# Attention with a routed expert layer: rotary halves projected once, values in paired slots, the gate folded into the output weights, ranking by the eight-largest instruction

**Profiler page.** The page is one execution under the profiler, slowest core; times in us unless marked ns, Lnnn a source line. Parts: engine busy times, 40 slices in busy tenths (PEclk is TensorE's granted clock), DMA queues, the critical chain, the costliest instruction groups (busy, mean ns, idle before and its releaser), DMA issues. The chain is left out here.

```text
span 1133.8 us, 30113 instructions
## 1 busy us (share of the span) xinstructions
PE 937.4 (83%) x10021; PEld 779.6 (69%) x10144; DVE 781.1 (69%) x1946; ACT 690.0 (61%) x1683; POOL 755.7 (67%) x839
## 2 busy tenths in 40 slices
PE   2579999999999999999999999883289999999300
PEld 1357777777777777777777777662189999999300
DVE  5587999999999999999999999742431111111286
ACT  1256656666666666566666565560377777777376
POOL 5665566776677667766776676335167777778475
PEclk9799999999999999999999999995599999999755
DMA  1554654565456536645654564411752323321465
GB/s 54 130 105 99 127 118 96 127 134 118 95 134 134 110 105 134 130 105 113 136 126 98 123 134 112 90 38 44 212 143 80 85 80 84 83 81 57 118 180 173
DMA packets 141315, 125.89 MB, mean 111 GB/s; under 512 B 13312, under 2 KB 109840, under 8 KB 141168
## 3 DMA queue, kind: packets, MB, share of 16 engines
q1 hardware_dynamic: 130064, 102.84, 39.5%
q0 software_dynamic: 8640, 17.97, 5.3%
q10 hardware_dynamic: 2464, 3.18, 1.0%
HBM read 32.23 MB, written 24.31 MB: 50 GB/s over the span
## 5 line engine op out<-in xcount | busy, mean ns | idle before, releaser
L542 ACT ACTIVATE p<-ps_exp 128x512 f32<-128x512 f32 x384 | 230.5, 602 | 189.6 <-PE ps_exp L984 123.2
L674 DVE TENSOR_REDUCE row_max<-ps_max 128x2 f32<-128x512 f32 x256 | 175.0, 684 | 31.8 <-PE ps_max L961 28.3
L398 POOL TENSOR_TENSOR rope_sum<-rope_cos,rope_sin 128x512 f32<-128x512 f32 x128 | 164.1, 1282 | 10.6 <-DVE rope_sin L718 10.4
L1289 POOL DMA_INDIRECT y_dram<-ys,xs x142 | 138.6, 976 | 47.7 <-issue 42.7
L1450 DVE TENSOR_TENSOR ys<-ps_y,b_sb 128x256 f32<-128x256 f32 x71 | 30.1, 424 | 196.9 <-PE ps_y L1523 195.8
L446 POOL DMA_INDIRECT xs_dram<-x,row_no x128 | 129.1, 1008 | 32.7 <-issue 31.8
L1523 PE MATMUL ps_y<-w_sb,hid 128*128 x1136 | 139.9, 277 | 3.4 <-DMA w_sb<-w 2.4
L1523 PEld LDWEIGHTS ps_y<-w_sb,hid 128*128 128x128 f32 x1136 | 133.7, 194 | 4.8 <-issue 4.0
L412 POOL TENSOR_TENSOR parts<-rope_sum,parts 128x512 f16<-128x512 f32 x64 | 74.4, 1163 | 71.0 <-ACT parts L485 71.0
L1344 ACT ACTIVATE hid<-ps_h,b_sb 128x256 f32<-128x256 f32 x284 | 111.4, 475 | 13.5 <-PE ps_h L1512 13.4
L860 PE MATMUL ps_rope<-xT,w_rope 128*128 128x256 f16 x768 | 98.4, 280 | 12.9 <-DVE rope_cos L718 12.9
(11 more groups left out here) (192 smaller groups left out, 2395.3 us busy)
## 6 DMA issues: line engine op xcount, KB each, us to landing
k_stack<-parts SPq DMA_DIRECT2D x96, 256.0 KB
q_stack<-parts SPq DMA_DIRECT2D x96, 256.0 KB
xs<-xs_dram SPq DMA_DIRECT2D x71, 132.0 KB, 2.3
y<-y_dram SPq DMA_DIRECT2D x32, 256.0 KB, 3.3
k_stack<-parts SPq DMA_DIRECT2D x96, 64.0 KB
q_stack<-parts SPq DMA_DIRECT2D x96, 64.0 KB
x_in<-x SPq DMA_DIRECT2D x32, 128.0 KB, 6.7
x_res<-x SPq DMA_DIRECT2D x32, 128.0 KB, 6.5
```

The lines of the kernel that those rows point to most:

```text
L398: g.tensor_tensor(rope_sum[:, s], rope_cos[:, s], rope_sin[:, s], ALU.add).then_inc(sum_done, 1)
L542: a.activation(dst, ps_exp[:, u % 2], ACT.Exp, scale=SCALE).then_inc(exp_done, 1)
L674: v.tensor_reduce(row_max[:, 1, h:h + 2], ps_max[:, u % 2].rearrange("p (h t) -> p h t", h=2), AX.X, ALU.max).then_inc(max_done, 1)
L1289: g.indirect_dma_start(out=y_dram, out_offset=bass.IndirectOffsetOnAxis(ap=xs[:, b.slot, r, C:C + 1].bitcast(I32), axis=0), in_=ys[:, b.sl ...
```

**Old kernel.**

| what | value |
|---|---|
| time, median of 3 runs | 1137.81 us (1135.59 to 1138.52) |
| profiled execution, its own time | 1135.81 us |
| its span | 1133.8 us |
| busy over the span | PE 937.4 us (83%), DVE 781.1 (69%), ACT 690.0 (61%), POOL 755.7 (67%) |
| 140 to 400 us (attention): 260 us | PE 246.78, DVE 246.5, ACT 165.82, POOL 184.02 us |
| 780 to 796 us (end of attention): 16 us | PE 0.74, DVE 3.2, ACT 0.56, POOL 9.58 us |
| 825 to 1063 us (experts): 238 us | PE 233.49, DVE 36.32, ACT 173.85, POOL 183.71 us |
| 1063 to 1133.8 us (combination): 70.8 us | PE 0, DVE 45.21, ACT 45.37, POOL 41.65 us, transfers 63% of their engines |

**Computes.**

```python
kv_c = x @ W_kv
kv_c = kv_c * rsqrt(mean(kv_c * kv_c, -1) + 1e-6) * g_kv
q_c = x @ W_q
k = concat([heads(kv_c @ W_kdec, 8), rope(heads(x @ W_krope, 32))])
q = concat([heads(q_c @ W_qdec, 8), rope(heads(q_c @ W_qrope, 32))])
v = heads(kv_c @ W_vdec, 8)
# rope(x) = x * cos + concat([-x2, x1]) * sin, x1 and x2 the halves of the 32
attn = softmax(causal(q @ k.T / sqrt(40)))
x = layernorm(x + (attn @ v) @ W_o)
probs = softmax(x @ gate_w.T)
top_w, top_i = top_k(probs, 2); top_w = top_w / (top_w.sum(-1) + 1e-9)
h = gelu(x @ w1[e] + b1[e])              # for each expert e
y = h @ w2[e] + b2[e]
x = layernorm(x + sum over the 2 experts of top_w * y)
```

**Patch.**

- The two halves of the rotary projection are computed once; the swapped copy of the weights goes away. VectorE multiplies each half with cosine and sine, and GpSimd subtracts for the first half and adds for the second. The products per batch fall from 40 to 20 of 256 columns.
- The rotary parts of a stack now go in two transfers of half the size, one for each half of the dimensions, and their pieces are half as long.
- The low parts of the queries are made by VectorE, no longer by GpSimd; the negated row maxima by ScalarE, no longer by VectorE.
- Two heads share a group of 32 columns of the output, so that all heads fit one bank; one copy and half the transposing products follow.
- The gate's weights are centred and multiplied with the output weights ahead of time; logits come with the output product, and the transpose and product of the normalised rows go away.
- Ranking uses the instructions for the eight largest values and their indices.
- The normalised rows are written once, to the tile that stays; x is loaded once into a ring of 8. A row's two expert results lie side by side in DRAM and come by one load. The pipeline has one step fewer at its end.

```diff
                 def stack(b, side, tile, at, part):
 
-                    rope = parts[:, b.par, side, part, 0:NG].rearrange("p g t -> p (g t)")
-                    rows_at = slice(3 * DC + at, 3 * DC + 3 * DR, 3)
-                    sp.dma_start(tile[rows_at, b.slot].rearrange("p (j g) t -> p j (g t)", j=4),
-                                 rope).then_inc(stacked[b.slot], 16)
+                    for half in range(2):
+                        first = 3 * DC + 3 * (DR // 2) * half + at
+                        sp.dma_start(tile[first:first + 3 * (DR // 2) - 2:3, b.slot].rearrange("p (j g) t -> p j (g t)", j=8),
+                                     parts[:, b.par, side, part, 2 * half:2 * half + 2].rearrange("p g t -> p (g t)")
+                                     ).then_inc(stacked[b.slot], 16)
                     first = DC * at
                     sp.dma_start(tile[first:first + DC, b.slot], parts[:, b.par, side, part, NG]).then_inc(stacked[b.slot], 16)
 
                 def step(at):
                     if b := at(4):
 
-                        wait(sp, x_lo_made, b.idx - RING + 1)
-                        sp.dma_start(x_in[:, b.slot], rows(b)(x)).then_inc(x_loaded[b.slot], 16)
-                    if b := at(0):
-                        wait(sp, resid_made, b.idx - RING + 1)
-                        sp.dma_start(x_res[:, b.slot], rows(b)(x)).then_inc(res_loaded[b.slot], 16)
+                        wait(sp, resid_made, b.idx - XIN + 1)
+                        sp.dma_start(x_in[:, b.idx % XIN], rows(b)(x)).then_inc(x_loaded[b.idx % XIN], 16)
...
-                    if b := at(-2):
-                        wait(sp, x1_made, 2 * b.idx + 2)
-                        sp.dma_start(x1_all[:, bass.ds(b.idx * RB, RB)], x1[:, b.slot, 0, :, 0:C]).then_inc(x1_kept[b.slot], 16)
-                run_all(NB, step, -4, 4, RING)
...
                 def rope_sum_of(b, n):
                         wait(pool, q_lo_made, 2 * b.idx - 1 + n)
                     else:
                         wait(pool, k_lo_made, 2 * b.idx + n - 1)
-                    g.tensor_tensor(rope_sum[:, s], rope_cos[:, s], rope_sin[:, s], ALU.add).then_inc(sum_done, 1)
+                    g.tensor_tensor(rope_sum[:, s], rope_cos[:, s], rope_sin[:, s],
+                                    ALU.add if s else ALU.subtract).then_inc(sum_done, 1)
 
                 def k_lo(b, n):
                     wait(pool, r_hi_made, 4 * b.idx + n + 1)
                                     rope_sum[:, n].rearrange("p (g t) -> p g t", g=2),
                                     parts[:, b.par, 0, 0, 2 * n:2 * n + 2, :], ALU.subtract).then_inc(k_lo_made, 1)
 
-                def q_lo(b, n):
-                    wait(pool, r_hi_made, 4 * b.idx + n + 3)
-                    if n == 0:
-                        wait_parts_free(pool, b)
-                    g.tensor_tensor(parts[:, b.par, 1, 1, 2 * n:2 * n + 2, :],
-                                    rope_sum[:, n].rearrange("p (g t) -> p g t", g=2),
-                                    parts[:, b.par, 1, 0, 2 * n:2 * n + 2, :], ALU.subtract).then_inc(q_lo_made, 1)
-
                 def rstd_kv_of(b):
-                    reads, used = counts(pool, 4 * b.idx + 4, b.idx)
+                    reads, used = counts(pool, READS * b.idx + READS, b.idx)
...
-                def oT_copy(b, half):
-                    act.wait_ge(pv_done, b.idx * 2 + half + 1)
-                    if half == 0:
-                        wait(act, o_ready, b.idx)
-                    copy(oT[:, 2 * half:2 * half + 2, :].rearrange("p g t -> p (g t)"), ps_out[:, :]).then_inc(oT_copied, 1)
+                def oT_copy(b):
+                    act.wait_ge(pv_done, b.idx * 2 + 2)
+                    wait(act, o_ready, b.idx)
+                    copy(oT[:, :, :].rearrange("p g t -> p (g t)"), ps_out[:, :]).then_inc(oT_copied, 1)
 
...
                     act.wait_ge(onT_ready, b.idx + 1)
                     copy(onT[:, :], ps_out[:, 0:T]).then_inc(onT_copied, 1)
 
-                def x1T_copy(b):
-                    act.wait_ge(x1T_ready, b.idx + 1)
-                    copy(x1T[:, :], ps_out[:, 0:T]).then_inc(x1T_copied, 1)
-
-                def logits_copy(b):
-                    act.wait_ge(logits_ready, b.idx + 1)
-                    wait(act, ranked, RANKING * b.idx)
-                    src = ps_out[:, 0:RB * E].rearrange("p (r e) -> p r e", r=RB)
...
+                def neg_max_of(b):
+                    act.wait_ge(max_done, b.idx * UNITS + UNITS)
+                    wait(act, neg_maxT_ready, b.idx)
+                    a.activation(neg_max[:, :, :].rearrange("p r h -> p (r h)"),
+                                 row_max[:, b.par].rearrange("p r h -> p (r h)"), ACT.Copy,
+                                 scale=-1.0 / MSCALE).then_inc(neg_max_made, 1)
...
                 def rope_parts(m):
 
                     for side in range(2):
-                        src = raw[:, side].rearrange("p (j g i) -> p g i j", j=4, g=NG)
-                        for sw in range(2):
-                            for half in range(2):
-                                h2 = half ^ sw
-                                yield (*(w_rope[:, side, sw, k].rearrange("p g (i j) -> p g i j", j=4)
-                                         [:, :, 16 * half:16 * half + 16, :] for k in range(m + 1)),
-                                       src[:, :, 16 * h2:16 * h2 + 16, :])
+                        src = raw[:, side].rearrange("p (j g a i) -> p a g i j", j=8, g=2, a=2)
+                        for half in range(2):
+                            yield (*(w_rope[:, side, half, k].rearrange("p g (i j) -> p g i j", j=8)
+                                     for k in range(m + 1)), src[:, half])
                 for hi, src in rope_parts(0):
...
 
+                dve.wait_ge(gate_mean_ready, 1)
+                dve.wait_ge(tables_in, 16)
+                v.tensor_tensor(centred[:, :], gate_t, ps_out[:, 0:E], ALU.subtract).then_inc(gate_centred, 1)
+                dve.wait_ge(gate_centred, 1)
+                v.tensor_copy(w_qkv[:, 0, QR + KR:], centred[:, :]).then_inc(gate_centred, 1)
+                dve.wait_ge(gate_centred, 2)
+                v.tensor_tensor(w_qkv[:, 1, QR + KR:], centred[:, :], w_qkv[:, 0, QR + KR:],
+                                ALU.subtract).then_inc(gate_centred, 1)
...
-                def neg_max_of(b):
-                    dve.wait_ge(max_done, b.idx * UNITS + UNITS)
-                    wait(dve, neg_maxT_ready, b.idx)
-                    v.tensor_scalar(neg_max[:, :, :].rearrange("p r h -> p (r h)"),
-                                    row_max[:, :, :].rearrange("p r h -> p (r h)"), -1.0 / MSCALE, None,
-                                    ALU.mult).then_inc(neg_max_made, 1)
-
...
                 def rope(b, n):
                     s = n % 2
-                    for sem_in, bank, table, dst, done in ((rope_a, 0, cos_sb, rope_cos, cos_done),
-                                                           (rope_b, 1, sin_sb, rope_sin, sin_done)):
-                        dve.wait_ge(sem_in, b.idx * 4 + n + 1)
+                    for bank, table, dst, done in ((s, cos_sb, rope_cos, cos_done), (1 - s, sin_sb, rope_sin, sin_done)):
+                        dve.wait_ge((rope_a, rope_b)[bank], b.idx * 2 + (n // 2 + 1))
                         wait(dve, sum_done, 4 * b.idx + n - 1)
                         v.tensor_tensor(dst[:, s].rearrange("p (g t) -> p g t", g=2),
                                         ps_rope[:, bank].rearrange("p (g t) -> p g t", g=2),
                                         table[:, :].unsqueeze(1).broadcast_to([P, 2, T]), ALU.mult).then_inc(done, 1)
+
+                def q_lo(b, n):
+                    dve.wait_ge(r_hi_made, b.idx * 4 + n + 3)
+                    if n == 0:
+                        wait_parts_free(dve, b)
+                    v.tensor_tensor(parts[:, b.par, 1, 1, 2 * n:2 * n + 2, :],
+                                    rope_sum[:, n].rearrange("p (g t) -> p g t", g=2),
+                                    parts[:, b.par, 1, 0, 2 * n:2 * n + 2, :], ALU.subtract).then_inc(q_lo_made, 1)
 
                 def norm(b):
...
                 def resid_of(b):
                     dve.wait_ge(attn_ready, b.idx + 1)
-                    dve.wait_ge(res_loaded[b.slot], b.turn * 16 + 16)
-                    v.tensor_tensor(resid[:, :, :].rearrange("p r c -> p (r c)"), ps_out[:, 0:RB * C],
-                                    x_res[:, b.slot].rearrange("p r c -> p (r c)"), ALU.add).then_inc(resid_made, 1)
+                    dve.wait_ge(x_loaded[b.idx % XIN], b.idx // XIN * 16 + 16)
+                    out = ps_out[:, 0:RB * (C + E)].rearrange("p (r c) -> p r c", r=RB)
+                    v.tensor_tensor(resid[:, :, :], out[:, :, 0:C], x_in[:, b.idx % XIN], ALU.add).then_inc(resid_made, 1)
+                    wait(dve, ranked, RANKING * b.idx - 2)
```

(185 more changed lines are left out.)

223 lines of the change are left out of this document (94 added, 129 removed).

**Estimate beforehand.** VectorE was taken as the bound: net 2.2 us less per batch, a step of about 20.2 us, 66 us over 30 full steps, plus about 6 us in the drain and perhaps 3 in the combination: 1063 us, between 1037 and 1092.

**After the run.** The edit saved 2.5% of the run time.

The changed kernel takes 1108.09 us (1107.82 to 1109.16), before it took 1137.16 in the same comparison: a ratio of 0.9747, 95% interval 0.973 to 0.9763, so about 29 us less. The forecast was 1063, between 1037 and 1092. The profiled execution has a span of 1106.1 us (before 1133.8). Times are medians of fast runs: one run of the experiment with GpSimd's operations cut short, at 1118.16 us over 1.5% above that kernel's fastest, is left out as slow.

What follows compares the result with a forecast made beforehand.

Steps and rivals of the forecast that it cites:

- the less likely case: Attention step: twice as many, smaller stacking transfers may end last, at a step of about 21.5 us, then 1100 us.
- three slow small operations of VectorE: Attention, removed from VectorE: negated maximum (1.24 us), member mask (1.23) and first comparison (1.09), counted in full.
- the two low parts of the queries: Attention, moved onto VectorE: priced by the like subtraction at 0.68 us each.
- eight small operations: Attention, added to VectorE: an estimated 1.3 us together, within 2.6 us put on per batch.
- the forecast's 21 of work less 2.2: Attention: VectorE, 5% free in 140 to 400 us, has about 21 us of work per batch and loses net 2.2.
- The forecast's sign of it: Stacking before: transfers begin at 512.8 us, still take 0.70 of engines at 524 to 527, next scores from about 532.
- TensorE was set aside: Attention: TensorE loses half of the rope products, drops below VectorE, and its saving is not added.
- the drain: End of attention: one step shorter and fewer ranking links, about 6 us of the nearly idle 780 to 796 us.
- The combination: Final combination: one load in place of two gives perhaps 3 us.
- The expert stage: Experts after attention: stays on TensorE and gives nothing.

**Why the prediction was wrong.**

**The direction was right, the size was not.** 29 us were gained where about 75 were forecast; 1108.09 us lies above the range of 1037 to 1092.

**The main cause.** A step of attention (one batch) fell from 22.40 to 21.65 us and not to 20.2, because two limits lie almost together there, and the forecast went by neither: it had the first without its new waits, and took the second for the less likely case. VectorE's operations still wait for GpSimd, which holds VectorE at about 21.3 us a step; and the transfers that stack the split parts of keys and queries hold it at about 21.6. Cutting GpSimd's operations short alone left the time at 1108.41 us and the step at 21.56, cutting the bytes of the stacks alone gave 1096.26 us and 21.27, both together 1072.38 us and 20.31. So neither limit alone, but the pair, kept the step from falling further. Over 27 full steps 20.6 us were gained, where 2.2 us each would have been 59.

**The step that failed first: the new operations were counted at their price standing free.** The forecast took 1.1 to 1.2 us off for each of three slow small operations of VectorE, called that a hidden wait, and put the two low parts of the queries (what is left of an f32 value beside its high f16 part) on at 0.68 us each and eight small operations at 1.3 together. The low parts took 1.31 us each and the mask of the picks (which marks each row's two experts) 1.62. The new ones wait for GpSimd. With GpSimd's operations cut short the same instructions took 676 and 178 ns; with the mask moved to a moment when GpSimd issues a scatter it took 0.19 us, and the next cast, of two elements, rose from 154 to 855 ns and ended with GpSimd's sum. With the low parts put back on GpSimd, the step stayed (21.71 us), and other operations of VectorE grew by 2.2 of the 2.6 us that it had lost. That the three old operations waited for GpSimd too is likely and was not tried: where GpSimd idled, at the end of attention, they took 0.17, 0.17 and 0.28 us. The wait belongs to the pair of engines, not to the operation that shows it.

The Trainium skill ("SBUF — State Buffer", section "Who interferes with whom") says that a VectorE instruction with two inputs in SBUF contends with a GpSimd instruction that reads SBUF, and that copies, casts and tensor-scalar operations can contend in their two-port modes. The trace agrees: a mask, of two inputs, at 1621 ns beside GpSimd's sum and 178 where GpSimd's operations are short, and a cast at 855 in place of 154.

**What VectorE lost in all.** Its busy time per step went from 21.24 to 20.83 us, 0.4 and not 2.2. With GpSimd cut short it is 18.75, and the forecast's 21 of work less 2.2 is 18.8: the total of the work held, though its estimated terms were not measured one by one. What was missing are the new waits, 2 x 0.63 + 1.44 = 2.7 us by the durations of the three operations, 2.1 by the busy time. The step fell by 0.3 us more than VectorE's busy time, as VectorE also idled less.

**The second step that failed: which limit is likeliest.** The forecast said that the stacking, in twice as many and smaller pieces, might end last at a step of 21.5 us and then give 1100 us, and held that for the less likely case. The step came within 0.15 us of that, in part by luck: without the waits for GpSimd the stacking gives 21.56, and without the stacking VectorE alone gives 21.27. The forecast's sign of it, transfers still at 0.70 of their engines 5 to 8 us ahead of the next step's scores in the kernel before, was less clear than it took it to be: three transfers of 128 KB of rows were issued behind the stacks there (from 520.84 us, landing 6.3 to 7.1 us after issue). What the forecast left out is that the stacking is part of a loop. In one step with GpSimd's operations cut short the first stack went out 5.3 us after the step's first scores, when its slot came free, and the next step's first scores came 15.9 us later, when the stack had landed: 21.3 us (21.26 from 498.03 to 519.29), with VectorE waiting. A further slot, with the stacks ahead of the row of negated maxima in the queue, might let the transfers start earlier; that was not tried.

**TensorE was set aside too simply.** The forecast had it drop below VectorE and counted nothing for it. With every rotary product issued twice in the changed kernel the time rose to 1151.44 us, above the 1137.1 of the kernel before, and VectorE idled 24.0 us in 380 us ahead of its main row reductions, mostly for TensorE's scores, where it had idled 3.7 (9.7 in 400 us before the change). So in the changed kernel longer runs of TensorE's products starve VectorE; only two banks of scores lie between the two. With the old number of products in the new order there is no gain at all. How much the halving gives alone was not run: the doubled products came in two runs, where the kernel before had four.

**Smaller terms.** From the 29th row of negated maxima to the end of attention 15.9 us were gained, 1.8 of them in two more full steps and 14.1 in the drain, where 6 were forecast. That the fewer links of copy, transpose and ranking count in full there, as the last batches are one chain, fits and was not tried. The start lost 4.3 us, with no term for it in the forecast. The combination lost 1.4 us where a gain of 3 was forecast, and the hand-over to the experts 1.4 more; the reasons stay open. The expert stage took 225.8 us in both, as forecast.

**Still open.** Whether the shorter pieces, the bytes or the number of issues make the stacks late. With the bytes cut and still 18 issues per step the steps took 21.27 and 20.31 us, so at 21.6 the issuing alone is not the limit; but the issues of a step now take 11.7 us (18, 505.11 to 516.79) where they took 8.0 (12, 512.76 to 520.80), and whole and halved pieces of the same bytes were not compared. In the 16 us from the first stack transfer the engines moved 146 GB/s after and 163 before. That says nothing of the pieces: 17 GB/s over 16 us are 0.27 MB, about the two transfers of 128 KB of rows per step that the change took away.

**What to carry to other kernels.**

Where a small operation of VectorE is slow for its size, look at what GpSimd runs beside it: the operation can be removed and the wait stay, since the next operation that meets GpSimd can take it over (here a cast, a tensor-scalar operation and a subtraction did). So count what GpSimd's operations cost VectorE as a sum per step, and price a moved operation beside its new neighbours. And where an engine is to lose time, look up the next limit in the same step first, a loop of slot, transfer and first use included; here it lay 0.3 us above the engine's own limit, and taking GpSimd's waits off VectorE alone gave nothing.

**What was not expected of the hardware.**

- A mask of 32 elements took 178 to 192 ns beside a scatter or short GpSimd operations, 1621 ns beside two GpSimd operations in a row, and 2120 ns in the kernel with more on GpSimd. In the drain, with GpSimd idle, the three operations of the kernel before that had taken 1.09 to 1.24 us took 0.17 us (negated maximum), 0.17 (member mask) and 0.28 (comparison).
- In the kernel after, with half the rotary products, TensorE is busy 10.60 us in 40 to 60 us, before 14.51, and its granted clock there is 0.59 of full speed, before 0.68, a mixture of the levels of 1.2 and 2.4 GHz. In 140 to 400 us it is 0.99. That the lower clock costs the start its 4.3 us was not tried.
